# Count stage of a graph network: two of 32 one-hot steps on GpSimd, clearing matmuls of 384 columns

**Profile.** How to read it: one execution, slowest core, us unless ns; L and a number is a source line. 1 busy time by engine, 2 the same in 40 slices (tenths; PEclk the granted TensorE clock), 3 DMA queues, 4 the chain that set the end, 5 groups by cost and what they waited for, 6 DMA issues and landing times. The chain is left out here.

```text
span 2035.6 us, 35285 instructions
## 1 busy us (share of the span) xinstructions
PE 1720.0 (84%) x10692; PEld 1210.2 (59%) x10692; DVE 1334.9 (66%) x3113; ACT 1064.3 (52%) x2345; POOL 848.4 (42%) x891
## 2 busy tenths in 40 slices
PE   6677789997999999677888898888888888888866
PEld 2567765556788877334555555555555555555555
DVE  5999967766433424686666666666676666666675
ACT  1688877754542344414455554555555455455556
POOL 2000000001000000377777777777777777777700
PEclk8655569998999999789999999999999999999977
DMA  3100000000530000333333333333333333333311
GB/s 105 36 2 2 2 9 0 0 12 21 153 113 1 1 6 1 94 86 91 96 94 99 97 96 96 97 95 94 95 97 95 95 95 98 95 93 99 82 35 32
DMA packets 132194, 133.01 MB, mean 65 GB/s; under 512 B 28887, under 2 KB 102062, under 8 KB 132014
## 3 DMA queue, kind: packets, MB, share of 16 engines
q1 hardware_dynamic: 104238, 73.55, 12.5%
q0 software_dynamic: 27776, 57.20, 11.2%
HBM read 125.84 MB, written 4.82 MB: 64 GB/s over the span
## 5 line engine op out<-in xcount | busy, mean ns | idle before, releaser
L2275 POOL DMA_INDIRECT rows<-x_l,src x856 | 822.3, 961 | 278.6 <-issue 258.1
L2400 ACT ACTIVATE bent<-psum 128x512 f32<-128x512 f32 x214 | 127.8, 597 | 534.2 <-PE psum L2302 531.2
L2302 PE MATMUL psum<-ident,rows 128*128 128x128 f32 x856 | 143.3, 291 | 158.2 <-DMA rows<-x_l,src 154.9
L2361 PEld LDWEIGHTS psum<-both,node_hot 128*128 128x128 f32 x1712 | 234.1, 194 | 63.8 <-issue 46.6
L2415 ACT ACTIVATE apart<-iota,rel 128x128 bf16<-128x128 f32 x856 | 270.4, 388 | 2.9 <-PE psum L2361 2.9
L2361 PE MATMUL psum<-both,node_hot 128*128 128x144 f32 x1712 | 260.0, 297 | 6.5 <-DVE acc L2548 6.5
L2458 DVE TENSOR_TENSOR bent<-psum,bent 128x512 f32<-128x512 f32 x214 | 147.6, 690 | 176.2 <-ACT bent L2400 174.9
L2296 PE MATMUL psum<-edges,w_e 128*128 128x512 f32 x428 | 222.3, 601 | 0.0
L2313 PE MATMUL psum<-bent,att_heads 128*128 128x512 f32 x428 | 221.8, 611 | 0.0
L2302 PEld LDWEIGHTS psum<-ident,rows 128*128 128x128 f32 x856 | 92.1, 143 | 210.3 <-DMA rows<-x_l,src 209.8
L2293 PEld LDWEIGHTS psum<-hot,x_r_parts 128*128 x1284 | 128.3, 100 | 132.8 <-issue 120.7
(11 more groups left out here) (347 smaller groups left out, 2366.2 us busy)
## 6 DMA issues: line engine op xcount, KB each, us to landing
rel_row<-e_rel_rows SPq DMA_DIRECT2D x107, 256.0 KB
edges<-edge_t SPq DMA_DIRECT2D x428, 32.0 KB
rows<-x_l,src POOLq DMA_INDIRECT x856
edge_part<-edge_t SPq DMA_DIRECT2D x40, 320.0 KB, 3.1
new<-e_new_before SPq DMA_DIRECT2D x26, 64.0 KB
new<-e_new_behind SPq DMA_DIRECT2D x26, 64.0 KB
ht<-x SPq DMA_DIRECT2D x6, 256.0 KB, 2.7
x_l<-rows SPq DMA_DIRECT2D x4, 320.0 KB
```

Of the source, the lines that this page charges most:

```text
L2275: e.indirect_dma_start(rows[:, g % ring, j * ROW:(j + 1) * ROW], None, k.xl, bass.IndirectOffsetOnAxis(ap=src[:, at:at + 1], axis=0)).then ...
L2302: final = e.matmul(z[:, j * P:(j + 1) * P], rows_at(g)[:, j * P:(j + 1) * P], k.ident[:, :], start=False, stop=j == 3, is_transpose=True)
L2361: final = e.matmul(to, near_hot[:, at, j, :], both[:, at, j, :], start=j % 2 == 0, stop=j % 2 == 1)
```

**Timings so far.**

| what | value |
|---|---|
| median of 3 runs | 2039.02 us (2035.27 to 2042.59) |
| profiled execution | 2037.39 us, span 2035.6 us |
| granted TensorE clock, mean of the execution | 0.912 |
| count stage | about 58 to 281 us |
| L874 counting matmuls | 1431, 164.6 us busy |
| L900 evictions | 179, 179.9 us busy, 1005 ns each |
| L833 comparisons, 62 to 282 us | 173 of full size, 1216 and 1190 ns each |

**Reference program.**

```python
edge_index = jnp.stack([src, dst])
h = relu(layernorm(x)); x = x + _L0_gnn_ref(h, edge_index, ...)   # gated messages, GRU
h = relu(layernorm(x)); x = x + _L1_gnn_ref(h, edge_index)        # three mean aggregations
h = relu(layernorm(x)); x = x + _L2_gnn_ref(h, src, dst, ...)     # mean aggregation and MLP
h = relu(layernorm(x)); x = x + _L3_gnn_ref(h, edge_index, edge_attr_32, ...)  # GATv2, feed-forward
# aggregation of a layer, over all edges:
summed = jax.ops.segment_sum(x[src], dst, num_segments=num_nodes)
```

**Change tried.** GpSimd makes the keys' one-hots of the last two steps of each odd chunk, one `tensor_scalar` per step, when the ring's slot is free; VectorE's comparison of the keys is shorter by one pair in those chunks. TensorE also waits for GpSimd's flag there. The clearing matmuls have 384 columns instead of 1; they still write zeros into the same two banks.

```diff
+CLEARED = 384
...
+        pool_hots, by_vector = k.flag("hots_by_gpsimd"), 7
+
+        def pairs_of(q):
+            return min(keep, s.csteps + s.csteps % 2 - q * keep) // 2
+
+        def lent(q):
+            return max(0, pairs_of(q) - by_vector) if q % 2 else 0
...
-                        wide_of = to.shape[3]
+                        wide_of, pairs = to.shape[3], few // 2
+                        if to is keys:
+                            pairs -= lent(q)
...
-                            to[:, q % ring, 0:few // 2, :, :], every.to_broadcast([P, few // 2, wide_of, 2]),
-                            of_step.to_broadcast([P, few // 2, wide_of, 2]), ALU.is_equal).then_inc(*hots.up())
+                            to[:, q % ring, 0:pairs, :, :], every.to_broadcast([P, pairs, wide_of, 2]),
+                            of_step[:, 0:pairs, :, :].to_broadcast([P, pairs, wide_of, 2]), ALU.is_equal).then_inc(*hots.up())
...
+            @block.gpsimd
+            def _(e):
+                for q in range(chunks):
+                    if lent(q) and q >= ring:
+                        e.wait_ge(counted.sem, counted.at(min(s.strides, (q - ring + 1) * per)))
+                    for i in range(2 * (pairs_of(q) - lent(q)), 2 * pairs_of(q)):
+                        at = q * keep + i
+                        e.tensor_scalar(keys[:, q % ring, i // 2, :, i % 2], c.keys[:, :, i % 2], c.key[:, at:at + 1], None,
+                                        ALU.is_equal).then_inc(*pool_hots.up())
...
-                    return e.matmul(bank, none[:, 0:P], none[:, 0:1], start=True, stop=True, skip_group_check=True)
+                    return e.matmul(bank, none[:, 0:P], none[:, 0:CLEARED], start=True, stop=True, skip_group_check=True)
...
-                    last = clear(k.bank[i][:, 0:1])
+                    last = clear(k.bank[i][:, 0:CLEARED])
...
-                    to_clear = [flat[:, 512 * i:][:, bass.ds(ahead, 1)] for i in range(2)]
+                    to_clear = [flat[:, 512 * i:][:, bass.ds(ahead, CLEARED)] for i in range(2)]
...
                         e.wait_ge(hots.sem, hots.at(2 * (j // per) + 2))
+                        if lent(j // per):
+                            e.wait_ge(pool_hots.sem, pool_hots.at(sum(2 * lent(q) for q in range(j // per + 1))))
```

**Estimate beforehand.** In the count stage TensorE's own loop was taken to set the pace, with VectorE and ScalarE nearly level. About -9 us from the clock, -3 us from shorter comparisons and +6 us of blocking gave 2033 us, range 2018 to 2052.

**After the run.** The kernel now needs 1.4% more time.

The kernel after takes 2065.77 us (median of 6 runs, 2060.92 to 2068.68); before it took 2037.53 us in the same set of runs. The ratio is 1.0138, 95% interval 1.0118 to 1.0158: 28 us slower.

The account below looks back on a forecast made before the run.

Parts of the forecast that it names:

- one GpSimd comparison at 0.2 to 0.3 us: Count stage: estimated time of each of 90 GpSimd instructions, from 443 ns for 128 elements with two inputs.
- The wide clears hold the clock at 2.4 GHz: Count stage: 1,768 columns per stride instead of 1,002 hold TensorE's clock; eight counting matmuls take 0.64 us instead of 1.00.
- The clock gives 9 us: Count stage: strides fall from 1.20 to about 1.10 us; about 8 us, plus 1 to 2 us in the next stage.
- The 1 to 2 us that I gave to the next stage: Stage after the count stage: gains 1 to 2 us because it starts at the full clock.
- The shorter comparison gives 3 us: Count stage: lending 2 of 16 steps in every second chunk saves VectorE 0.15 us in two chunks, -3 us in all.
- VectorE is blocked by GpSimd, 6 us: Count stage: VectorE waits while GpSimd works, partly in VectorE's idle time; +6 us in the sum.
- The route to a slower end that I named: Count stage: clock stays at 0.50, clears cost 0.64 us instead of 0.21 in each of 179 strides; about 2090 us.
- Blocking alone, 2046 us: Count stage: all of GpSimd's time falls on VectorE as full blocking, with nothing else; about 2046 us.

**Why the prediction was wrong.**

**The outcome.** I forecast 2033 us (2018 to 2052) and the kernel took 2065.77 us. In the count stage VectorE makes one-hots (matrices of zeros and ones that stand for the edges' sources and keys) in chunks of 16 steps, into a ring of three chunks; TensorE multiplies them in strides of 8 steps. The main cause of the loss is that TensorE now waits for one-hots that GpSimd delivers late. The loan of two steps to GpSimd, without the wide clears, gives 2063.33 us against 2040.86 us before; with the same GpSimd instructions written to a tile that nobody reads, and nobody waiting, the kernel took 2041.06 us. By the length of the count stage, the 28.3 us split into 2.2 us for the wide clears (384 columns instead of 1), 3.9 us for the bare wait instruction in TensorE's stream (measured with 45 waits that are always satisfied), and the other 22 us for GpSimd's lateness. (The 2.2 us for the clears are not resolved in the whole time: ratio 0.9997, 0.9983 to 1.0011.)

**The step that failed.** My sum charged GpSimd's work to VectorE, at 6 us, and had no term for TensorE waiting for GpSimd's flag. I also put one GpSimd comparison at 0.2 to 0.3 us; it took 0.63 us where VectorE paused, and 1.98 us on average.

**"The wide clears hold the clock at 2.4 GHz": right for the wide clears alone, not throughout with the loan.** The granted clock from 60 to 280 us went from 0.52 to 1.00 with the wide clears alone, and eight counting matmuls from 1.00 to 0.64 us. In the kernel after it was 0.95: six times in the stage it fell back to the 1.2 GHz level, and eight matmuls behind TensorE's longest pause took 1.00 us again. What this cost is inside the 22 us; no run separates it. By the Trainium skill, "TensorE: Matmul & The Clock Gate", section "What's actually happening", the clock is low by default and activity releases it; the rise from 0.50 to 1.00 agrees.

**"The clock gives 9 us": wrong, it gave nothing.** With the wide clears alone the kernel took 2040.62 us against 2040.86. I had taken TensorE's pace for the pace of its array. In the first half of the stage VectorE was busy without a pause in either kernel (39.97 and 39.96 us from 80 to 120 us), so there was little to gain there, as I had allowed for. Where it did pause, three strides took 3.64 us at the half clock and 3.70 us at the full one. The array's saving became idle time where the addresses of the next three strides are loaded. The 1 to 2 us that I gave to the next stage are too small to be seen in these runs. With the addresses loaded for two strides at a time the kernel was 13 us slower (ratio 1.0064), so the stream in which the loads stand is on the path. The trace had hinted at it: already before the change TensorE stood idle 0.8 us at every third stride, and the eviction that it needed there had ended about 1.5 us before it went on.

**"The shorter comparison gives 3 us": the shortening was right, the gain was not.** VectorE's comparison of the keys fell from 1190 to 1063 ns where GpSimd wrote memsets, but that kernel took 2047.49 us, 7 us more than before. VectorE already waited 8.7 us in the stage for slots that TensorE freed; work taken from it lengthens that wait. It was 17.8 us with the memsets and the shorter comparisons, and 13.7 us with full comparisons and one more wait of TensorE that is always satisfied; the stage took 232.1 and 231.8 us.

**"VectorE is blocked by GpSimd, 6 us": the contention was right, its direction and size wrong.** In a later stage I saw a small VectorE instruction take 0.82 instead of 0.16 us beside GpSimd, and charged GpSimd's time to VectorE. In the count stage it is GpSimd that is held up: 1.98 us on average for an instruction that takes 0.63 us at its shortest, while VectorE's full comparisons of the lows went from 1216 to 1233 ns. With memsets of the same elements instead of the comparisons, GpSimd took 0.24 us each. By the Trainium skill, "SBUF — State Buffer", section "Who interferes with whom", a VectorE instruction with two SBUF inputs contends with GpSimd's reads but not with its mere writes. The traces agree: 2.37 us for the reading instruction when nobody waits for it, 0.24 us for the writing one.

**Where lateness becomes time.** GpSimd may start when the slot of the ring comes free, and TensorE wants the flag two chunks later: four strides, about 4.9 us at 3.70 us for three. Two GpSimd comparisons took up to 5.0 us where VectorE didn't pause. So there is no slack for the flags. In the kernel after, TensorE's waits for GpSimd's flag are 11, with 6.6 us in all; with the loan alone they are 14, with 10.0 us. The rest of the loss stands elsewhere. TensorE's idle time at the loads of addresses was 61.0 us with the loan alone against 50.5 us before, and 74.8 us in the kernel after against 65.3 us with the wide clears alone. That a late flag also delays the load behind it in TensorE's stream would explain this; it is argued, not shown.

The longest wait of the kernel after, 3.61 us, came when one GpSimd comparison was held for 7.70 us while VectorE made seven comparisons back to back; it ended 0.50 us after VectorE paused. Most others met two or three of VectorE's comparisons, with or without a pause. Why this one was held longer is not shown. When TensorE stops, ScalarE stops with it, and VectorE once the ring is full. I priced the blocking as a sum of engine times and did not ask who waits for GpSimd.

One choice in the change may make the lateness worse: GpSimd makes the last two of a chunk's 16 steps, but TensorE waits for them ahead of the first. No run here moves the wait to the second stride.

**The route to a slower end that I named** (the clock stays low, 2090 us) was not the one taken. Its price doesn't follow from its terms either: 0.43 us more in each of 179 strides is 77 us, which would give 2116 us. Blocking alone, 2046 us, pointed at the right pair of engines.

**What to carry to other kernels.**

Before giving a busy engine's work to an idle one, ask whether the two share a way into SBUF, which of them will be held up, and by what time the result is needed. Here two instructions that a helper executes in 0.63 us each took up to 5.0 us beside the busy engine, for a reader that came 4.9 us later. And before paying for a faster clock, compare the length of a whole period with the array's work in it; idle time that recurred here at a load of registers was not bought back by faster matmuls.

**What the runs showed of the hardware.**

- The contention between GpSimd and VectorE is lopsided in this stage, where VectorE works nearly without a pause. A GpSimd instruction with 0.63 us of work got its end about once in 2.4 us, the time of two VectorE comparisons, and one took 15.28 us; VectorE's comparisons lost 4 to 29 ns on average (with GpSimd's results not awaited).
- A wait of TensorE on a flag that has long been set is not free here: 45 of them lengthened the stage by 3.9 us.
- Zero products of 384 columns, two per stride of eight 125-column matmuls, ran at a granted clock of 1.00 from 60 to 280 us (0.52 with products of one column). With GpSimd's late flags as well it was 0.95, and after the stall of 3.6 us the matmuls ran at the lower level again.
